# Image tokens as rows with fused weights and row statistics, and text, queries and keys by groups of two batches, in a one-core fusion block

**Profiler page.** How to read it: one execution, slowest core, us unless ns; L and a number is a source line. 1 busy time by engine, 2 the same in 40 slices (tenths; PEclk the granted TensorE clock), 3 DMA queues, 4 the chain that set the end, 5 groups by cost and what they waited for, 6 DMA issues and landing times.

```text
span 121.1 us, 2472 instructions
## 1 busy us (share of the span) xinstructions
PE 106.1 (88%) x842; PEld 82.5 (68%) x842; DVE 67.6 (56%) x209; ACT 76.4 (63%) x185; POOL 44.2 (37%) x58
## 2 busy tenths in 40 slices
PE   5976899686999989996998978988899999999990
PEld 5964666534666665664565546667799999999980
DVE  5022566977498998587555985759464151112121
ACT  2102579855997537647674569954996777667730
POOL 2003006004935957070403079284640995100000
PEclk9999999999999999999999999999999999999998
DMA  3995989500000000000000000000000010010000
GB/s 70 390 411 168 315 381 479 218 0 5 0 5 5 0 0 0 5 0 0 5 0 0 0 0 3 8 0 0 0 30 0 30 35 0 30 33 0 30 30 30
DMA packets 3083, 8.22 MB, mean 68 GB/s; under 512 B 256, under 2 KB 2304, under 8 KB 2944
## 3 DMA queue, kind: packets, MB, share of 16 engines
q1 hardware_dynamic: 1872, 6.96, 15.0%
q10 hardware_dynamic: 1200, 1.13, 2.9%
HBM read 7.36 MB, written 0.72 MB: 67 GB/s over the span
## 4 chain that ended last, share of the span: by engine, by line
PE 56%; ACT 18%; DVE 11%; DMA 5%; issue 4%; POOL 4%; DVEq 0%
PE ps L1083 56%; DMA patch_in<-patches 5%; DVE q_pair L801 2%; ACT hid_slots L632 2%; DVE score_bias L902 2%; ACT qk_sum L621 1%; POOL s_all L418 1%; DVE score_neg_max L898 1%; POOL s_all L420 1%; ACT L686 1%; ACT L678 1%; DVE k_seq L808 1%; POOL k_dec L395 1%; ACT q_seq L504 1%; ACT sq L611 1%
## 5 line engine op out<-in xcount | busy, mean ns | idle before, releaser
L455 POOL COPY w_slots<-expert_w 128x1029 f32 x8 | 8.5, 1094 | 10.0 <-issue 5.6
L1083 PE MATMUL ps<-hid_slots,w_slots 128*128 128x177 f32 x64 | 11.1, 315 | 0.9 <-ACT hid_slots L632 0.9
L418 POOL TENSOR_SCALAR_AFFINE_SELECT s_all<-s_all 128x256 f32<-128x256 f32 x16 | 7.0, 459 | 12.3 <-ACT s_all L580 12.3
L1083 PEld LDWEIGHTS ps<-hid_slots,w_slots 128*128 128x128 f32 x64 | 9.9, 190 | 2.0 <-issue 1.1
L1083 PE MATMUL ps<-sq,prm 128*128 128x354 f32 (+2 forms) x24 | 9.9, 495 | 1.3 <-ACT sq L607 0.7
L632 ACT ACTIVATE hid_slots<-ps,w_slots 128x177 f32<-128x177 f32 x32 | 10.4, 418 | 1.0 <-PE ps L1083 1.0
L1083 PE MATMUL ps<-k_sum,w_slots 128*128 128x177 f32 x64 | 10.8, 315 | 0.0
L1047 DVE SCALAR_TENSOR_TENSOR rden<-eo_slots,gate_all,acc_sb 128x177 f32<-128x177 f32 x8 | 3.9, 485 | 11.4 <-ACT eo_slots L693 11.4
L1083 PE MATMUL ps<-q_pair,k_dec 32*128 32x98 f32 (+1 forms) x128 | 8.6, 380 | 1.8 <-ACT sq L599 1.2
L1083 PEld LDWEIGHTS ps<-k_sum,w_slots 128*128 128x128 f32 x64 | 9.9, 190 | 0.3
L580 ACT ACTIVATE s_all<-ps 128x904 f32<-128x904 f32 x8 | 7.4, 922 | 4.1 <-PE ps L1083 4.1
(11 more groups left out here) (142 smaller groups left out, 245.6 us busy)
## 6 DMA issues: line engine op xcount, KB each, us to landing
expert_w<-experts SPq DMA_DIRECT2D x1, 4116.0 KB, 12.4
out<-rden SPq DMA_DIRECT2D x8, 88.5 KB, 1.7
prm<-params SPq DMA_DIRECT2D x1, 645.0 KB, 8.7
patch_in<-patches ACTq DMA_DIRECT2D x1, 588.0 KB, 5.6
patch_in<-patches SPq DMA_DIRECT2D x1, 588.0 KB, 7.2
h<-text ACTq DMA_DIRECT2D x2, 256.0 KB, 10.0
patch_w<-w_patch SPq DMA_DIRECT2D x1, 384.0 KB, 5.4
prm<-params SPq DMA_DIRECT2D x1, 351.5 KB, 6.1
```

The lines of the kernel that those rows point to most:

```text
L418: nc.gpsimd.affine_select(low[:, j], low[:, j], [[0, 2], [1, LO]], ALU.is_ge, 0.0, base=0, channel_multiplier=-1).then_inc(late_masked, 1)
L455: nc.gpsimd.tensor_copy(w_fix[u % 8], expert_w[:, bass.ds(e, 1), :].rearrange("p a n -> p (a n)"))\
L1083: return nc.tensor.matmul(*args, **kw)
```

**Old kernel.**

| quantity | value |
|---|---|
| time, median of 3 runs (lowest to highest) | 123.35 us (122.55 to 123.38) |
| profiled execution | 122.99 us |
| its span | 121.1 us |
| granted TensorE clock, mean | 0.997 |
| TensorE matmul busy | 106.1 us (88%) |
| VectorE busy | 67.6 us (56%) |
| ScalarE busy | 76.4 us (63%) |
| GpSimd busy | 44.2 us (37%) |
| chain that ended last | PE 56%, ACT 18%, DVE 11%, DMA 5%, issue 4%, POOL 4% |

**Computes.**

```python
x = patches @ W_patch + b_patch + pos_embed            # 8 x 49 x 128
coords = x @ W_coord + b_coord                         # 8 wide
spinor = x @ W_spinor + b_spinor                       # 4 wide
K0 = jnp.sum(spinor * spinor, axis=-1)
x_enh = (coords @ W_embed + b_embed) * K0[..., None] + x
x_norm = (x_enh - mu) * jax.lax.rsqrt(var + EPS) * ln_gamma + ln_beta
h = jnp.concatenate([x_norm @ W_out + b_out, txt], axis=1)      # 8 x 177 x 128
h = h + attention(layernorm(h))   # q = elu + 1, k = elu + 1, 8 heads, decay, output layernorm
h = h + experts(layernorm(h))     # pooled gate, top 2 of 8, gelu(gelu(h w1 + b1) w2 + b2)
```

**Patch.** Image tokens become rows. After the embedding, which stays feature-major, each tile of two batches (98 tokens) is multiplied by the identity, so that its tokens lie on the partitions, and by a matrix fused in the kernel from the coordinate and embedding weights. The squared spinor sum comes from an accumulating activation, mean and variance from `bn_stats` and `bn_aggr` along the row, and the output projection uses one matrix with centering, gamma and projection fused. Rows are turned back to columns after enhancement and after the output. Two tiles form a chain, side by side in two banks, and there are two chains. Text normalization, queries and keys go by groups of two batches (256 text columns, 354 query columns) in place of the four sets. Loads of patch weights, patches and parameters are split and reordered, two constant tables are made in the kernel, 8 products in place of 10 run ahead of the embedding, and `scores(0)` stands after the second chain's projection but ahead of its turns back.

```diff
+CHAINS = ((0, 1), (2, 3))
+CODES = SPINOR_AT + SPINOR
+MS = D + SPINOR
...
+        CHAIN_BANKS = ((0, 1), (VALUE, AV))
+        SETUP_BANK = AV
+        TEXT_BANKS = (2, 3, POST_X, POST_Y)
+        QK_BANKS = ((0, 1), (POST_X, POST_Y), (POST_X, POST_Y), (POST_X, POST_Y))
...
-            sp.dma_start(patch_w[:], w_patch).then_inc(patch_w_loaded, 16)
+            sp.dma_start(patch_w[:, 0:SPLIT, :], w_patch[:, 0:SPLIT, :]).then_inc(patch_w_loaded[0], 16)
             sp.dma_start(prm[:, 0:EARLY_COLS], params[:, 0:EARLY_COLS]).then_inc(early_params_loaded, 16)
-            sp.dma_start(patch_in[:, 1, :, :], patches[:, 1, :, :]).then_inc(patches_loaded[1], 16)
-            sp.dma_start(prm[:, EARLY_COLS:PARAM_COLS], params[:, EARLY_COLS:PARAM_COLS]).then_inc(params_loaded, 16)
+            sp.dma_start(patch_w[:, SPLIT:PATCH_CHUNKS, :], w_patch[:, SPLIT:PATCH_CHUNKS, :])\
+                .then_inc(patch_w_loaded[1], 16)
+            sp.dma_start(prm[:, EARLY_COLS:MID_COLS], params[:, EARLY_COLS:MID_COLS]).then_inc(mid_params_loaded, 16)
+            sp.dma_start(patch_in[:, 1, SPLIT:PATCH_CHUNKS, :], patches[:, 1, SPLIT:PATCH_CHUNKS, :])\
+                .then_inc(patches_loaded[1][1], 16)
+            sp.dma_start(prm[:, MID_COLS:LOADED_COLS], params[:, MID_COLS:LOADED_COLS]).then_inc(params_loaded, 16)
             sp.wait_ge(text_loaded[1], 16)
...
-            pool.wait_ge(decay_ready, 2)
             pool.wait_ge(masks_ready, 3)
             add_beta(0)
             add_beta(1)
+            add_beta(2)
+            add_beta(3)
+            decay_keys(1)
+            mask_copies(0)
             multiply_sums(0)
-            mask_copies(0)
+            mask_copies(1)
             multiply_sums(1)
-            mask_copies(1)
-            decay_keys(TEXT_B)
             mask_copies(2)
+            decay_keys(2)
             mask_copies(3)
+            decay_keys(3)
             multiply_sums(2)
             mask_copies(4)
             mask_copies(5)
...
-            nc.scalar.dma_start(patch_in[:, 0, :, :], patches[:, 0, :, :]).then_inc(patches_loaded[0], 16)
-            nc.scalar.dma_start(set_view(h, TEXT_A), text[:, 0:BATCH // 2, :]).then_inc(text_loaded[0], 16)
-            nc.scalar.dma_start(set_view(h, TEXT_B), text[:, BATCH // 2:BATCH, :]).then_inc(text_loaded[1], 16)
+            for c in range(2):
+                part = slice(c * SPLIT, (c + 1) * SPLIT)
+                nc.scalar.dma_start(patch_in[:, 0, part, :], patches[:, 0, part, :]).then_inc(patches_loaded[0][c], 16)
+            nc.scalar.dma_start(pairs_of_half(h_text, 0), text[:, 0:BATCH // 2, :]).then_inc(text_loaded[0], 16)
+            nc.scalar.dma_start(patch_in[:, 1, 0:SPLIT, :], patches[:, 1, 0:SPLIT, :])\
+                .then_inc(patches_loaded[1][0], 16)
+            nc.scalar.dma_start(pairs_of_half(h_text, 1), text[:, BATCH // 2:BATCH, :]).then_inc(text_loaded[1], 16)
             nc.scalar.preload_act_table_set("natural_log_exp_and_others")
...
+            def token_weights():
+                act.wait_ge(tok_weights_done, 1)
+                nc.scalar.activation(w_tokens[:], bank(SETUP_BANK, D), ACT.Identity).then_inc(tok_weights_ready, 1)
+                nc.scalar.activation(b_tokens[:], bank(SETUP_BANK, D, slice(0, TILE), at=D), ACT.Identity)\
+                    .then_inc(tok_weights_ready, 1)
...
+            def spinor_square(k):
+                act.wait_ge(codes_done, k + 1)
+                for i, t in enumerate(CHAINS[k]):
+                    nc.scalar.activation(spinor_sq[:, t, :], rows_place(k, 1, i, SPINOR, MS, at=D), ACT.Square,
+                                         accum_out=k0[:, t:t + 1]).then_inc(k0_ready, 1)
...
+            def keep_enh_cols(k):
+                act.wait_ge(enh_turned, k + 1)
+                nc.scalar.activation(tiles_of(enh_cols, k).rearrange("p n c -> p (n c)"), cols_of_chain(k, 0),
+                                     ACT.Identity).then_inc(enh_cols_ready, 1)
...
+            def enh_rstd(k):
+                two = slice(tiles_before(k), tiles_through(k))
+                act.wait_ge(enh_stats_ready, tiles_through(k))
+                nc.scalar.activation(tok_rstd[:, 0, 0, two], tok_stats[:, 0, two, 1], ACT.Ln, bias=eps_col[0:TILE, 0:1])\
+                    .then_inc(enh_log, 1)
+                act.wait_ge(enh_log, k + 1)
+                nc.scalar.activation(tok_rstd[:, 0, 1, two], tok_rstd[:, 0, 0, two], ACT.Exp, scale=-0.5)\
+                    .then_inc(enh_rstd_ready, 1)
...
+            def image_beta(k):
+                act.wait_ge(h_turned, k + 1)
+                nc.scalar.activation(images_of(h_beta, k), cols_of_chain(k, 1).rearrange("p (b l) -> p b l", l=PATCHES),
+                                     ACT.Identity, bias=P("attn_beta")).then_inc(image_beta_ready, 1)
...
+            def q_parts(g):
+                act.wait_ge(q_done[g], 1)
+                nc.scalar.activation(gcols(q_exp, g), bank(QK_BANKS[g][0]), ACT.Exp, bias=P("b_q"))\
+                    .then_inc(q_parts_ready[g], 1)
+                nc.scalar.activation(gcols(q_seq, g), bank(QK_BANKS[g][0]), ACT.Relu, bias=P("b_q"))\
+                    .then_inc(q_parts_ready[g], 1)
...
+            decays()
+            token_weights()
+            square_text(0)
             spinor_square(0)
-            manifold_bias(0)
-            square_of_set(TEXT_A)
-            tok_square(0)
-            log_of_set(TEXT_A)
-            tok_rstds(0)
-            rstd_of_set(TEXT_A)
-            decays()
-            q_exponent(TEXT_A)
-            square_of_set(IMG_A)
-            q_positive(TEXT_A)
+            square_text(1)
+            keep_enh_cols(0)
+            enh_rstd(0)
+            rstd_text(0)
+            h_rstd(0)
+            rstd_text(1)
+            image_beta(0)
+            q_parts(0)
             spinor_square(1)
-            log_of_set(IMG_A)
-            rstd_of_set(IMG_A)
-            k_parts(TEXT_A)
-            manifold_bias(1)
-            q_parts(IMG_A)
-            k_parts(IMG_A)
-            tok_square(1)
-            square_of_set(TEXT_B)
-            tok_rstds(1)
-            log_of_set(TEXT_B)
-            rstd_of_set(TEXT_B)
+            k_parts(0)
+            keep_enh_cols(1)
+            enh_rstd(1)
+            q_parts(1)
...
+            def code_weights():
+                dve.wait_ge(code_rows_done, 1)
+                dve.tensor_copy(code_rows[:], bank(SETUP_BANK, 128, slice(0, CODES))).then_inc(code_rows_ready, 1)
+                dve.tensor_tensor(manifold_col[:], P("b_embed"), bank(SETUP_BANK, 1, at=D), ALU.add)\
+                    .then_inc(code_rows_ready, 1)
+                dve.wait_ge(code_rows_ready, 2)
+                dve.tensor_scalar(manifold_bias[:], ones[:, 0:TILE], manifold_col[:], None, ALU.mult)\
+                    .then_inc(manifold_bias_ready, 1)
...
+            def add_positions(t):
+                a, i = t // 2, t % 2
                 dve.wait_ge(embed_done, a + 1)
-                dve.scalar_tensor_tensor(out=shaped(x_tok[:, a, :]), in0=shaped(tok_bank(a, 0)), scalar=P("b_patch"),
-                                         in1=P("pos").unsqueeze(1).to_broadcast([128, BATCH // 2, PATCHES]),
+                dve.scalar_tensor_tensor(out=pairs_of(x_tile(t)), in0=pairs_of(bank(VALUE, TILE, at=i * TILE)),
+                                         scalar=P("b_patch"),
+                                         in1=P("pos").unsqueeze(1).to_broadcast([128, PER, PATCHES]),
                                          op0=ALU.add, op1=ALU.add).then_inc(x_ready, 1)
...
+            def keep_x_rows(k):
+                n = len(CHAINS[k])
+                dve.wait_ge(x_split, k + 1)
+                dve.tensor_copy(tiles_of(x_rows, k).rearrange("p n c -> p (n c)"),
+                                bank(CHAIN_BANKS[k][0], n * D, slice(0, TILE))).then_inc(x_kept, 1)
...
+            def enhance(k):
+                dve.wait_ge(x_kept, k + 1)
+                for i, t in enumerate(CHAINS[k]):
+                    dve.wait_ge(k0_ready, tiles_through(k))
+                    dve.scalar_tensor_tensor(out=enh_rows[:, t, :], in0=rows_place(k, 1, i, D, MS), scalar=k0[:, t:t + 1],
+                                             in1=x_rows[:, t, :], op0=ALU.mult, op1=ALU.add).then_inc(enh_ready, 1)
...
+            def enh_stats(k):
+                for t in CHAINS[k]:
+                    dve.wait_ge(enh_ready, t + 1)
+                    dve.bn_stats(tok_sums[:, 0, t, :], enh_rows[:, t, :]).then_inc(enh_summed, 1)
+                for t in CHAINS[k]:
+                    dve.wait_ge(enh_summed, t + 1)
+                    dve.bn_aggr(tok_stats[:, 0, t, :], tok_sums[:, 0, t, :]).then_inc(enh_stats_ready, 1)
...
+            def tokens(k):
+                if k == 0:
+                    dve.wait_ge(tok_weights_ready, 2)
+                dve.wait_ge(enh_rstd_ready, k + 1)
+                dve.wait_ge(tokens_done, k + 1)
+                for i, t in enumerate(CHAINS[k]):
```

(241 more changed lines are left out.)

454 lines of the change are left out of this document (210 added, 244 removed).

**After the run.** The edit cost 5.4% of the run time.

The changed kernel takes 130.08 us (129.17 to 131.13, 4 runs) against 122.95 us (122.49 to 123.38, 4 runs) for the kernel before: 1.0545 times as long, 95% interval 1.0443 to 1.0647. It is slower by 7.1 us between these medians, 6.7 by the ratio. The profiled execution took 130.97 us, its span is 129.2 us against 121.1 us.

A forecast was written before the change was run, and what follows sets the result against it. The prediction took the first 45 us as set by a row of small dependent steps, not any engine's sum. Some 2 us gained by mask(4) should reach the end: 123.35 - 2.2 = 121.1 us, between 118.0 and 124.4.

The forecast's parts named there:

- the first scores would start near 24.5 us: Start of the kernel: scores(0), needing only the first group's queries and keys, starts near 24.5 us, 4.4 us earlier than 28.9.
- The thirteen small steps: First embedding, ended near 8.5 us, to normalized image columns: thirteen steps from positions to copy, about 0.65 us each, ending near 17.
- most of this would be lost on VectorE's tail: Ahead of mask(0): second chain's tail, second group's elu and projection weights keep VectorE busy; mask(0) near 30 us against 30.55.
- the new order would gain: Behind mask(0): mask(1) to mask(3) go ahead of later groups' work; mask(3) near 40.3 against 42.68, mask(4) 45.5 against 47.38.
- a shift reaches the end: Behind mask(4) to the end: the program is the same, so some 2 us of gain should reach the end.
- The way to end slower: Short row instructions cost more, second chain's tail 3 us later, mask(0) near 33, time about 125; slower by over 1%: 0.23.

**Why the prediction was wrong.**

The prediction was 121.1 us, a gain of 2.2; measured were 130.08 against 122.95 us, a loss of 7.1. The main cause is that the change pushed work of the second half into the attention stretch, where the engines have no room, and that it did so in two places. About 3.5 us are lost between the second batch's scores and the sixth's, because queries and keys of groups 2 and 3 (batches 4 to 7) now stand there whole; this part alone, put into the kernel before, made it 2.4 us slower (125.4 against 123.02). Another 5.5 us in the profiled execution, 4.65 in a trace of a kernel that is the same up to there, are lost between the first and the second batch's scores, where the rest of the second chain now lies. There, mending VectorE's order (the first mask ahead of the second chain's last copy, the projection weights earlier) and TensorE's clock (thrown-away products in its idle time) together took 2.9 us off the changed kernel (127.21 us). The gain at the start, which was to pay for all, was 0.9 us in the one trace and 2.1 us in the other.

The fifth mask was forecast at 45.5 us and came at 55.47. Of these 10.0 us, 3.5 were lost ahead of the first scores, 1.4 between them and the first mask, and 5.0 behind the first mask.

**That the first scores would start near 24.5 us, 4.4 us earlier.** They started at 28.02, 0.9 earlier. The thirteen small steps were about as long as forecast: from the split of the tokens into rows, at 12.42 us, to normalized columns at 19.9 us they took 7.5 us for twelve of them, 0.62 each. The sum failed on its start. It put at nothing the products that the change itself puts on TensorE ahead of the split: fused weights, bias rows and a text centering, 2.9 us between the end of the embedding and the split; and the embedding ended at 9.5 us, not near 8.5. TensorE's first 12.3 us, 58 instructions without a wait, became the chain, where before the chain was the load of the patches. From the normalized columns to the first scores it took 8.1 us where 7.5 were forecast. There, ScalarE had the first group's query exponentials done at 21.8 us, but VectorE, idle from 20.7 to 23.2 us, took them only at 25.27, because its program puts the second chain's copy, enhancement and statistics ahead of them. No run altered this order, so what it costs is not shown.

**That most of this would be lost on VectorE's tail ahead of the first mask, at 30 us.** The mechanism was right, the size was not: the mask started at 34.95 us, 6.9 us behind the first scores where 5.5 were forecast; the rest of the miss is the late start. TensorE had been idle for 1.63 us ahead of the first scores, its granted clock fell to 0.50, and its instructions from 28 to 35 us took 6.98 us in place of 4.26 with the clock held up. VectorE's copy of the second chain waited 1.86 us for them; queries, keys and projection weights still followed. Either cure alone found the other's wait: with the clock held up, TensorE waited 2.58 us for VectorE (129.45 us in all); with VectorE's order mended, TensorE was still at half clock in the traced execution (129.95 us, median of four 128.3), while the one execution that kept a mean clock of 1.0 took 127.28 us, as with both cured. With both cured, the two scores lie 6.28 us apart, against 4.04 before. Of these 2.2 us, 1.6 are more work on TensorE (busy for 5.67 against 4.04 us), although 1.89 us of queries and keys that lay there before have moved away. What lies there now and did not before are turns of the second chain and the text's centering and variance; no run took those out, so which of them cost is argued, not shown.

**That behind the first mask the new order would gain, with the fourth mask at 40.3 and the fifth at 45.5 us.** This is the step that failed outright. From the first mask to the fourth and the fifth, 10.3 and 15.5 us were forecast, a gain against 12.13 and 16.83 in the kernel before; it took 13.75 and 20.52. The prediction priced VectorE alone in this stretch. TensorE was full there already: in the kernel before, it was busy for 16.3 of the 17.1 us between the second and the sixth batch's scores. The new queries and keys are 1.43 and 1.46 us of products in it, where 0.94 us stood before. VectorE has the same groups' elu and pairing of queries to do, and two slowed scans, before it reaches the third batch's division, so that the attention product behind it waits 1.2 us. Leaving out one group's queries and keys shortened the stretch by 1.8 us and the kernel from 127.21 to 125.15 us; moving the same products behind the scores gave nothing (1.0536 times the kernel before, against 1.0545).

**That behind the fifth mask the program is the same, so a shift reaches the end.** Right: from the sixth batch's scores to the end, the kernels took 71 us in every trace, so every microsecond lost earlier arrived whole.

**The way to end slower** that the prediction named, VectorE's short row instructions dearer than allowed, the second chain's tail 3 us late and nothing made up, had the right sign but gave 125 us. Its reason did not hold, as the first chain's steps took 0.62 us each where 0.65 were allowed, and it did not see that more would be lost behind the first mask.

**What to carry to other kernels.**

Work that moves from a stage full of waits into a stage whose engines are busy can cost its length there, even if the sum of work stays the same: price a new order engine by engine in the stretch that receives the work, TensorE too. Weights fused in the kernel are products on the path of the first tile unless they run while something else is awaited. Where two waits face each other, curing one shows the other, so a cause is not refuted by the small gain of its cure alone.

**What the runs showed of the hardware.**

The granted clock fell from 1.00 to 0.50, the lower of its two levels (1.2 GHz), in the changed kernel behind an idle time of 1.63 us on TensorE; it was at 0.50 from about 27.5 to 34 us although TensorE was busy from 28 us on. In another trace of the same program up to there, the same idle time of 1.63 us ended at 26.79 us, and the clock was at 0.50 only from 28.5 to 31.7 us. Idle times of 1.42 us (in the kernel before with late queries by groups) and of 2.58 us (in the changed kernel with the clock held up) passed without such a fall, so the length of one idle time does not tell.

At the start of these programs the products ran at about half their later rate, although the recorded clock is 1.00: the first eight products of constants (16 instructions) took 5.09 us in one trace and 4.28 us in another with the same order up to there, where five of them (10 instructions) later took 1.67 us. Before the change this was hidden, as TensorE had to wait 0.50 us for the patches anyway. With the embedding right behind them (its first 6 instructions took 1.62 and 1.16 us), it moved the first scores by 1.2 us between the two traces (28.02 and 26.79) of kernels that are the same up to there; from the next product on, the way to the first scores took 20.36 us in both.

Two scans of VectorE over 177 columns took 1.91 us in the changed kernel while GpSimd masked scores and then formed decayed keys, both products of two tensors in SBUF, against 0.93 us for the same pair in the kernel before, where GpSimd was idle. The Trainium skill, SBUF — State Buffer, "Who interferes with whom", states that a VectorE instruction with two SBUF inputs contends with a GpSimd instruction that reads SBUF. The trace agrees here: the scan reads decay and keys from SBUF, and GpSimd needed 1.23 us for the masks in place of 0.60. It does not agree everywhere: in the kernel before, a pair of scans took 0.94 us, no longer than with GpSimd idle, although GpSimd read a tensor in SBUF all the while. These two rows, VectorE's and GpSimd's, show it:

```profile
29.70 0.94 DVE L820 TENSOR_TENSOR_SCAN k_sum<-lam,k_seq 128x177 f32<-128x177 f32 x2
```

```profile
28.91 2.06 POOL L409 TENSOR_SCALAR h_beta<-h,prm 128x708 f32<-128x708 f32 x1 [8.85 <-DVE h L780]
```
